# The experts' product turned round and fused with the second product, in 32 steps

### What does this kernel compute?

```python
# x: (2, 8192, 1024); 16 heads of 64, causal local attention over 256 tokens
x = layernorm(x + attention(x), eps=1e-5)
def ffn(hidden_states, Wr, W1, b1, Wo, bo, gamma, beta):   # W1 (8, 1024, 4096), Wo (4096, 1024)
    x = hidden_states.reshape(-1, H)
    router_logits = x @ Wr.T
    expert_idx = jnp.argmax(jax.nn.softmax(router_logits, axis=-1), axis=-1)
    inter = jnp.zeros((x.shape[0], W1.shape[2]), dtype=x.dtype)
    for e in range(E):
        mask = (expert_idx == e)[:, None].astype(x.dtype)
        inter = inter + mask * jax.nn.gelu(x @ W1[e] + b1[e], approximate=False)
    y = inter @ Wo + bo + x
    mu = jnp.mean(y, axis=-1, keepdims=True)
    var = jnp.mean(jnp.square(y - mu), axis=-1, keepdims=True)
    return (y - mu) * jax.lax.rsqrt(var + 1e-12) * gamma + beta
x = layernorm(x + ffn(x), eps=1e-5)
```

### What does the change do?

The first product is turned round: the weights are the stationary operand and the transposed tokens the moving one, so that h comes out transposed, 128 hidden columns by 128 tokens (a window), and is what the second product needs; the bias is added by ScalarE with the GELU. The work runs in 32 steps of 128 hidden columns. A step holds the weights of all experts for these columns (two loads of 1 MB, double-buffered) and computes 23 windows: 8 in which the expert is fixed, read from the ring directly, and 15 whose expert is found at run time and whose weights VectorE copies to one of three buffers first. ScalarE writes the windows one after the other into a compact buffer of h, each over the padding of the one before, so 16 tiles of tokens remain. The second product adds pairs of earlier steps' pieces (a unit: one tile of 128 tokens, two steps) into a float32 sum in SBUF, on VectorE, 8 units in each of the steps 2 to 29; the last four steps' pieces follow after the loop. The residual and the bias are added to the sum by accumulating DMAs. The rows stay sorted to the end, where the store puts them in their places. h is not in DRAM any more, and one block holds the whole program.

```diff
+NDYN = 15
+NSTEP = 32
+NWC = 3
+STEPW = 16384
+PIECE = 2176
+NXB = 6
+NTAB = 37
...
+    def ffn_load(e, s, half):
+        c0 = (s % 2) * STEPW + half * 8192
+        e.dma_start(wring[:, c0:c0 + 8192].bitcast(BF16).rearrange("p (k i) -> p k i", i=2048),
+                    d_w[s, :, half * 4096:(half + 1) * 4096].rearrange("p (k i) -> p k i", i=2048)
+                    ).then_inc(q_w[(s % 2) * 2 + half], 16)
...
+    def p_win(w):
+        c0 = (w % 2) * 512
+        return p2[(w % 4) // 2][:, c0:c0 + 128]
+    p_y = [p2[2 + i][:] for i in range(2)]
...
+    def xg_tile(j):
+        return t_xga[:, j * C:(j + 1) * C] if j < 16 else t_xgb[:, (j - 16) * C:(j - 15) * C]
+    def wait_w(e, s, half):
+        e.wait_ge(q_w[(s % 2) * 2 + half], 16 * (s // 2 + 1))
+    def has_units(s):
+        return 2 <= s < 30
...
     def ffn_sync(e):
...
+        for t in range(NTT):
+            b = t % NXB
+            if t >= NXB:
+                e.wait_ge(s_z2, t - NXB + 1)
+            e.dma_start(t_xb[:, b * C:(b + 1) * C], bcast_src(d_bet, 0, C)).then_inc(q_bt[b], 16)
...
+    def ffn_gpsimd(e):
...
+        e.wait_ge(q_sp[0], 16 * 8)
+        e.wait_ge(q_sp[1], 16 * 8)
+        for s in range(2, NSTEP):
+            w_next(e, s)
+            if s % 2 == 1 and s >= 5:
+                wo_load(e, (s - 1) // 2)
+            if s in (7, 8):
+                e.wait_ge(q_perm, 16)
+                for t in range(8 * (s - 7), 8 * (s - 6)):
+                    e.wait_ge(s_ya, 2 * 16 + t + 1)
+                    e.indirect_dma_start(
+                        t_y[:, t * C:(t + 1) * C], None,
+                        d_x1, IndirectOffsetOnAxis(ap=t_perm[:, t:t + 1], axis=0),
+                        bounds_check=row_top, oob_is_err=True,
+                        compute_op=ALU.add).then_inc(q_y[t], 16)
+            if s in (9, 10):
+                for t in range(8 * (s - 9), 8 * (s - 8)):
+                    e.wait_ge(s_ya, 3 * 16 + t + 1)
+                    e.dma_start(t_y[:, t * C:(t + 1) * C], bcast_src(d_bo, 0, C),
+                                accum_op=ALU.add).then_inc(q_y[t], 16)
+        for t in range(NXB):
+            ffn_x1(e, t, row_top)
+        for t in range(3, NTT + 3):
+            ffn_store(e, t - 3, row_top)
+            if NXB <= t + 3 < NTT:
+                ffn_x1(e, t + 3, row_top)
+        e.wait_ge(q_o, 16 * NTT)
+    def ffn_x1(e, t, row_top):
+        b = t % NXB
+        e.wait_ge(q_bt[b], 16 * (t // NXB + 1))
+        e.indirect_dma_start(
+            t_xb[:, b * C:(b + 1) * C], None,
+            d_x1, IndirectOffsetOnAxis(ap=t_perm[:, t:t + 1], axis=0),
+            bounds_check=row_top, oob_is_err=True, compute_op=ALU.add
+        ).then_inc(q_xb[b], 16)
...
+    def w_next(e, s):
+        e.wait_ge(s_wc, NDYN * (s - 1))
+        e.wait_ge(s_hm, NP * (s - 2) + NE)
+        ffn_load(e, s, 0)
+        ffn_load(e, s, 1)
+    def wo_load(e, g):
+        if g >= 2:
+            e.wait_ge(s_ym, 16 * (g - 1))
+        c0 = (g % 2) * 2048
+        e.dma_start(t_wo[:, c0:c0 + 2048], d_wo[g]).then_inc(q_wo[g % 2], 16)
+    def ffn_store(e, t, row_top):
+        e.wait_ge(s_out, t + 1)
+        e.indirect_dma_start(
+            d_out, IndirectOffsetOnAxis(ap=t_perm[:, t:t + 1], axis=0),
+            t_y[:, t * C:(t + 1) * C], None,
+            bounds_check=row_top, oob_is_err=False).then_inc(q_o, 16)
...
     def ffn_tensor(e):
...
+        ffn_transpose(e, 0)
+        ffn_transpose(e, 1)
+        for s in range(NSTEP):
+            for k in range(NE):
+                if s == 0:
+                    ffn_transpose(e, k + 2)
+                    e.wait_ge(s_xe, k + 1)
+                if k % 4 == 0:
+                    wait_w(e, s, k // 4)
+                c0 = (s % 2) * STEPW + k * 2048
+                ffn_window(e, s, k, wring[:, c0:c0 + 2048].bitcast(BF16))
+                if has_units(s):
+                    for i in range(sum(units_after[:k]), sum(units_after[:k + 1])):
+                        ffn_unit(e, s, i)
+            for d in range(NDYN):
+                if s == 0:
+                    if d + NE + 2 < NP:
+                        ffn_transpose(e, d + NE + 2)
+                    e.wait_ge(s_xe, d + NE + 1)
+                n = NDYN * s + d
+                e.wait_ge(s_wc, n + 1)
+                c0 = (n % NWC) * 1024
+                ffn_window(e, s, NE + d, t_wc[:, c0:c0 + 1024])
+        for t in range(NTT):
+            ffn_last_unit(e, t)
...
+    def ffn_window(e, s, k, w):
+        n = NP * s + k
+        if n >= 4:
+            e.wait_ge(s_gel, n - 3)
+        x = xg_tile(k)
+        for kc in range(NKC):
+            mm = e.matmul(p_win(n), w[:, kc * 128:(kc + 1) * 128], x[:, kc * 128:(kc + 1) * 128],
+                          start=(kc == 0), stop=(kc == NKC - 1))
+        mm.then_inc(s_hm, 1)
+    def piece(s, t):
+        c0 = (s % 4) * 2 * PIECE + t * 256
+        return ht[:, c0:c0 + 256].bitcast(BF16)
+    def ffn_unit(e, s, i):
+        g, t = s // 2 - 1, 8 * (s % 2) + i
+        u = 16 * g + t
+        if t == 0:
+            e.wait_ge(s_gel, NP * (2 * g + 2))
+            e.wait_ge(q_wo[g % 2], 16 * (g // 2 + 1))
+        if u >= 2:
+            e.wait_ge(s_ya, u - 1)
+        elif u == 0:
+            e.wait_ge(s_xe, NP)
+        for half in range(2):
+            for i2 in range(2):
+                c0 = (g % 2) * 2048 + i2 * 1024 + half * 512
+                mm = e.matmul(p_y[u % 2][:, half * 512:(half + 1) * 512], piece(2 * g + i2, t),
+                              t_wo[:, c0:c0 + 512], start=(i2 == 0), stop=(i2 == 1))
+        mm.then_inc(s_ym, 1)
+    def ffn_last_unit(e, t):
+        u = NU + t
+        if t == 0:
+            e.wait_ge(s_gel, NP * NSTEP)
+            e.wait_ge(q_wo[0], 16 * 8)
+            e.wait_ge(q_wo[1], 16 * 8)
+        e.wait_ge(s_ya, u - 1)
+        for half in range(2):
+            for i4 in range(4):
+                c0 = i4 * 1024 + half * 512
+                mm = e.matmul(p_y[u % 2][:, half * 512:(half + 1) * 512], piece(28 + i4, t),
+                              t_wo[:, c0:c0 + 512], start=(i4 == 0), stop=(i4 == 3))
+        mm.then_inc(s_ym, 1)
...
     def ffn_scalar(e):
...
         ffn_evict(e, 0)
+        ffn_evict(e, 1)
+        e.wait_ge(q_b1t, 16)
+        for s in range(NSTEP):
+            for k in range(NP):
+                n = NP * s + k
+                if s == 0 and k + 2 < NP:
+                    ffn_evict(e, k + 2)
+                if k == 0 and s == 1:
+                    e.wait_ge(s_xt, NP)
+                if k == 0 and s >= 4:
+                    e.wait_ge(s_ym, 16 * (s // 2 - 1))
+                e.wait_ge(s_hm, n + 1)
+                if n >= 1:
+                    e.wait_ge(s_gel, n)
+                e.reg_add(to, start[k], ht_at + (s % 4) * 2 * PIECE)
+                h_out = ht[:, bass.ds(at_to - ht_at, 256)].bitcast(BF16)
+                if k < NE:
+                    b0 = (k * NSTEP + s) * 4
+                    b_in = t_b1[:, b0:b0 + 4].bitcast(F32)
+                else:
+                    e.reg_add(bias, boff[k - NE], b1_at + 4 * s)
+                    b_in = t_b1[:, bass.ds(at_bias - b1_at, 4)].bitcast(F32)
+                e.activation(h_out, p_win(n), AF.Gelu, bias=b_in).then_inc(s_gel, 1)
+        for i in range(NTT + 1):
+            if i < NTT:
+                ffn_rstd(e, i, 0, i if i < 1 else 2 * i - 1)
+            if i >= 1:
+                ffn_rstd(e, i - 1, 1, 2 * i if i < NTT else 2 * NTT - 1)
...
+    def ffn_rstd(e, t, second, n):
+        c0 = t * 8 + 4 * second
+        s_mean, s_done, eps = (s_m2, s_r2, 0) if second else (s_m1, s_r1, 1)
+        e.wait_ge(s_mean, t + 1)
+        e.activation(t_junk[:], t_y[:, t * C:(t + 1) * C], AF.Square,
+                     bias=t_st2[:, c0 + 1:c0 + 2],
+                     accum_out=t_st2[:, c0 + 2:c0 + 3]).then_inc(s_sq, 1)
+        e.wait_ge(s_sq, 2 * n + 1)
+        e.activation(t_st2[:, c0 + 3:c0 + 4], t_st2[:, c0 + 2:c0 + 3], AF.Ln, scale=1.0 / C,
+                     bias=t_eps[:, eps:eps + 1]).then_inc(s_sq, 1)
+        e.wait_ge(s_sq, 2 * n + 2)
+        e.activation(t_st2[:, c0 + 3:c0 + 4], t_st2[:, c0 + 3:c0 + 4], AF.Exp,
+                     scale=-0.5).then_inc(s_done, 1)
...
     def ffn_vector(e):
+        e.wait_ge(s_arg, 4 * NTT)
         e.memset(t_oh[:, 16 * NE:17 * NE], 0.0).then_inc(s_oh, 1)
...
+        for s in range(NSTEP):
+            if has_units(s):
+                for i in range(6):
+                    ffn_add(e, s, i)
+                ffn_copy(e, s, 0, woff, addr)
+                ffn_add(e, s, 6)
+                ffn_copy(e, s, 1, woff, addr)
+                ffn_copy(e, s, 2, woff, addr)
+                ffn_add(e, s, 7)
+                for d in range(3, NDYN):
+                    ffn_copy(e, s, d, woff, addr)
+            else:
+                for d in range(NDYN):
+                    ffn_copy(e, s, d, woff, addr)
+        for i in range(NTT + 2):
+            if i < NTT:
```

(263 more changed lines are left out.)

441 lines of the change are left out of this document (85 added, 356 removed).

### What does the profiler show before the change?

One profiled execution on the slowest core, in us unless ns is written; L12 is line 12 of the kernel. 1 busy time (PEld: TensorE's weight loads), 2 busy tenths in 40 slices (PEclk: granted clock), 3 DMA queues, 4 the chain that ended last, 5 costly groups with the idle time before them and its releaser, 6 DMA issues.

```text
span 1546.4 us, 24424 instructions; the slowest of 8 cores (1526.4 to 1546.4 us)
## 1 busy us (share of the span) xinstructions
PE 1189.3 (77%) x7302; PEld 642.1 (42%) x7393; DVE 585.7 (38%) x1259; ACT 462.6 (30%) x1066; POOL 233.2 (15%) x201
## 2 busy tenths in 40 slices
PE   0487889889898866139499788796978739999895
PEld 0364666657566543114133223232322224544452
DVE  0048777787787775100000000000000005676565
ACT  0144544444445432014222212021121202323232
POOL 3010110111101100320001001010100031454341
PEclk9999889888898856559699898897989869999998
DMA  9960110111101290585968898988989882434431
GB/s 155 187 165 16 55 43 29 52 49 40 42 29 43 54 179 14 129 172 167 180 138 149 177 174 171 180 162 179 158 172 174 165 220 76 137 110 134 138 110 55
DMA packets 65083, 184.65 MB, mean 119 GB/s; under 512 B 9964, under 2 KB 34732, under 8 KB 53700
## 3 DMA queue, kind: packets, MB, share of 16 engines
q0 software_dynamic: 17984, 109.88, 39.0%
q1 hardware_dynamic: 46980, 73.21, 14.5%
HBM read 220.64 MB, written 51.31 MB: 176 GB/s over the span
## 4 chain that ended last, share of the span: by engine, by line
DMA 25%; PE 24%; DVE 3%; issue 2%; ACT 2%; POOL 2%; SPq 0%; DVEq 0%; ACTq 0%; POOLq 0%
DMA h_scratch<-hst 18%; PE p L907 12%; PE p L925 8%; DMA xg<-xg_scratch 4%; DMA hg<-h_scratch,sloti 2%; PE p L896 2%; PE p L948 1%; DMA x<-x_scratch 1%; POOL xg_scratch L813 1%; DVE z L1049 1%; DVE z L1047 1%; POOL xbe L849 1%; ACT hst L963 1%; PE p L936 1%; ACT u L983 0%
## 5 line engine op out<-in xcount | busy, mean ns | idle before, releaser
L907 PE MATMUL p<-ring,xgT 128*128 x1435 | 381.6, 410 | 4.8 <-issue 3.1
L1017 DVE COPY hT<-p 128x1024 bf16<-128x1024 bf16 x2 | 1.4, 692 | 620.9 <-PE p L948 620.9
L963 ACT ACTIVATE hst<-p 128x512 bf16<-128x512 f32 x184 | 107.0, 600 | 397.5 <-DMA h_scratch<-hst 207.6
L925 PE MATMUL p<-wo,hT 128*128 128x512 bf16 x995 | 222.3, 380 | 2.6 <-ACT hT L975 1.0
L907 PEld LDWEIGHTS p<-ring,xgT 128*128 128x128 bf16 x1472 | 137.2, 103 | 199.3 <-issue 85.7
L533 ACT ACTIVATE prob<-p_s,nmax 128x384 bf16<-128x384 f32 x256 | 146.4, 577 | 238.0 <-DVE nmax L603 238.0
L925 PEld LDWEIGHTS p<-wo,hT 128*128 128x128 bf16 x1024 | 99.7, 98 | 119.0 <-issue 2.3
L896 PE MATMUL p<-b1p,pick 24*128 24x512 bf16 x184 | 74.9, 407 | 75.1 <-ACT hst L963 59.2
L603 DVE TENSOR_REDUCE nmax<-p_s 128x1 f32<-128x384 f32 x256 | 129.9, 548 | 0.2
L599 DVE TENSOR_TENSOR p_s<-p_s,masks_sb 128x256 f32<-128x256 f32 (+1 forms) x256 | 101.3, 441 | 44.2 <-PE p_s L386 33.5
L224 POOL DMA_DIRECT2D ring<-w_all x64 | 34.1, 536 | 464.4 <-PE p L907 458.3
(11 more groups left out here) (120 smaller groups left out, 1361.2 us busy)
## 6 DMA issues: line engine op xcount, KB each, us to landing
ring<-w_all POOLq DMA_DIRECT2D x64, 1024.0 KB, 24.1
h_scratch<-hst SPq DMA_DIRECT2D x184, 128.0 KB, 12.0
xn<-x_own SPq DMA_DIRECT2D x16, 512.0 KB, 5.6
x_scratch<-xn SPq DMA_DIRECT2D x16, 512.0 KB, 2.8
wo<-w_all POOLq DMA_DIRECT2D x8, 1024.0 KB, 27.3
x<-x_scratch SPq DMA_DIRECT2D x16, 512.0 KB, 5.1
out<-o SPq DMA_DIRECT2D x16, 512.0 KB, 3.0
xg_scratch<-x1b SPq DMA_DIRECT2D x23, 256.0 KB, 22.9
```

What stands on the lines that cost most here:

```text
L907: mm = e.matmul(p_h[g % 6], t_xgT[:, j * C + kc * 128:j * C + (kc + 1) * 128], ring[:, bass.ds(at_addr - RING, 1024)].bitcast(BF16), start ...
L925: mm = e.matmul(p_y[tt % 2][:, half * 512:(half + 1) * 512], t_hT[:, (tt % 2) * FF + ic * 128:(tt % 2) * FF + (ic + 1) * 128], t_wo[:, ic ...
L963: e.activation(t_hst[:, h0:h0 + 512], p_h[g % 6], AF.Gelu).then_inc(s_gel, 1)
```

### How fast was the old version?

| | |
|---|---|
| time, median of 3 runs | 1547.43 us (1540.63 to 1613.36) |
| profiled execution: time, span | 1547.96 us, 1546.4 us |
| PE, PEld, DVE, ACT, POOL busy, share of the span | 77%, 42%, 38%, 30%, 15% |
| TensorE clock granted, mean of core 0 | 0.869 |
| DMA moved, HBM read, HBM written | 184.65 MB, 220.64 MB, 51.31 MB |
| largest share of the chain that ended last | DMA 25% (stores of h 18%), PE 24% |

### Did it help?

Change in run time: -3.4%.

The changed kernel takes 1494.65 us (median of 10 runs, 1490.62 to 1497.64) against 1549.62 us before: a ratio of 0.966, 95% interval 0.963 to 0.968, or about 54 us less. In some runs one die shows a lower granted clock and the time is some per cent longer: the medians given here are over all runs, the ratios over the others alone. The profiled execution has a span of 1492.8 us on its slowest core, against 1546.4 before.

A forecast was written before the change was run, and what follows sets the result against it. Transfers bound the old first product; in the new steps no engine exceeds 20 us, but they take turns. 700 + 40 (first step) + 40 (three without units) + 588 (28 steps) + 90 (last stage) = 1458 us, range 1375 to 1545.

The forecast's parts named there:

- the first step of the prediction: Old kernel's first product: its 58 weight loads and the stores of h bound it, at 0.89 DMA share.
- The 21 us forecast for a step: Each of 28 steps: first eight windows with their adds about 12 us, the 15 copied windows about 9.
- a window: TensorE, 23 per step: eight 128-column matmuls, each with a new weight, 0.49 us a window, 11.2 us a step.
- a weight copy: VectorE, 15 per step: from SBUF about half the 0.69 us of a copy from PSUM, 5 to 10 us together.
- an add: VectorE, 8 per step: near 1.23 us each, 9.8 us a step.
- A GELU: ScalarE, 128 columns with its own wait and address sums: estimated 0.55 us, 12.7 us a step.
- The rival: Weight copies cost VectorE 1.23 us like adds: step 28 us, end about 1655 us; chance of any slower result 0.14.
- the 28 steps: The steps with units of the second product: 21 us each, 588 us together.
- The last stage: After the loop: last sums and both normalisations about 5 us a tile, 80, plus 10 to drain: 90 us.
- The first step: First of the 32 steps, from 700 us: keeps the 40 us of the first pass.
- the other three steps without units: Steps without second-product work: between PE's 11 and the transfers' 15 us each, 40 us together.

### Why was the prediction right, and which terms were off?

**The main cause of the measured 54 us is that the limit which DMA set to the first product is gone.** The old kernel loaded 67 MB of the experts' weights and stored 24 MB of h in that product alone, with the DMA engines busy 0.89 of the time, and TensorE waited; the second product used them at 0.34. With the stores left out, the old kernel fell from 1549.0 to 1422.7 us. The fused kernel spreads the loads over both products' work: in its undisturbed steps the DMA share is 0.60, TensorE is busy 335 of 368 us, and storing h again costs the kernel only 11 us (1506.0 against 1494.7). Two losses of the fused kernel stand against this gain: a burst of transfers cost it 54 us, and its last stage took 115.5 us; both are told below.

**That transfers bound the first product, the first step of the prediction, was right.** How they did so was narrowed by two runs of the old kernel. Twice as many buffers for h gave nothing (1555.0 against 1544.2 us), so it wasn't the few buffers against a long landing time; leaving the stores out gave 126 us. The stores were issued from SyncE's queue and the loads from GpSimd's, and still the chain that ended last has stores landing after 42 us in every chunk from the third on, where the median of all was 12 (start and length of two of them, then the row of all stores):

```profile
831.78 42.55 DMA h_scratch<-hst
...
897.63 42.73 DMA h_scratch<-hst
```
```profile
h_scratch<-hst SPq DMA_DIRECT2D x184, 128.0 KB, 12.0
```

The Trainium skill says in "DMA: Bandwidth & Descriptors", section "Issuing engines are not separate DMA queues", that transfers run on the same 16 DMA engines and interleave, whichever engine starts them; by that rule a second queue brings no room, and the trace agrees: in 500 us of the first product the packets of the two queues took 74.2% and 14.2% of the same 16 engines' time, and the stores landed after 42 us.

TensorE's lighter work (no bias matmuls, no transposes of h) brings little while the transfers bind: with the bias matmuls left out of the old kernel, TensorE was busy 36 us less in the last six chunks and these took 396.8 us in place of 401.9. That kernel took 1525.4 us, with an interval that reaches no change. What the lighter work is worth in the fused kernel, where TensorE nearly sets the pace, no run shows.

**The 21 us forecast for a step was right.** 18 undisturbed steps took 20.4 us each, with a window at 0.45 us where TensorE doesn't wait (0.49 forecast), a weight copy at 0.43 (about half of 0.69 forecast) and an add at 1.22 (1.23). A GELU took 0.37 us, without its wait, where 0.55 with it was estimated. The rival, that a copy costs as much as an add and a step 28 us, did not come true.

**Three other terms were mis-sized, and partly offset one another.**

- The sum had nothing for the accumulating DMAs that bring the residual and the bias into the float32 sum; the 28 steps were put at 588 us and took 626.6. This is the step that failed. 32 such DMAs, issued in four steps in a row, stand in the same queue as the weight loads, whose landing grew from 8.5 to 33.4 us; the steps before 979 us took 55 us more than their due. With the same DMAs spread over 24 steps the kernel took 1440.3 us, 54 less: nearly the whole loss was the burst. Whether the place in the queue made the loads late or the full DMA engines (a share of 1.04 in these steps) stays open, as spreading changes both.
- The last stage, put at 90 us, took 115.5 (1377.3 to 1492.8 us). VectorE's passes over a tile take 5.1 us where nothing waits, as forecast; but VectorE also waited 15.9 us for the gathers of x1, and 12.4 us passed between its last pass and the end, where the sum had 10 us for all that. Without these gathers the stage lasted 100 us in the trace, though the time (1486.1 us) isn't clear of the changed kernel's. In the old kernel this work went on beside the second product; here TensorE has only 42 us to do in it.
- The first step was put at 700 to 740 us, as long as the first pass before. It ended at 705.4: it does a thirty-second of the product, not an eighth, and it began 14 us earlier (first transposes at 657.25 against 671.25 us). The old kernel changed from one block to the next there, and VectorE was idle for 10.2 us just then, as its line by shape shows below; in the changed kernel, which has one block, the same memset starts 0.3 us after the instruction before it. The other 4 us lie ahead of that point.

```profile
L1000 DVE MEMSET oh<- 128x8 bf16 x1 | 0.1, 65 | 10.2 <-PEq L654 10.2
```

The forecast of 1458 us thus missed by -34.6 (first step) + 5.2 (the other three steps without units, 45.2 for 40) + 38.6 (28 steps) + 25.5 (last stage), or 34.8 us before rounding, which leads to the span of 1492.8 us. That the first step, put too long, hid half of the 69 us by which the others were too short is luck.

### What carries over to other kernels?

When a stage is full of transfers and its neighbour has room, mixing the two is worth more than adding buffers: storing h cost 126 us in the full stage, where twice the buffers gave nothing, and 11 in the mixed one, there with fewer bytes in longer rows (16.8 MB in rows of 4 KB, in place of 24 MB in rows of 1 KB). Count every transfer that a fusion adds, and look at what it stands in front of: a burst in the queue of double-buffered loads cost 54 us, and with the same transfers one or two to a step a step took 20.6 us, against 20.4 without any. A last stage that used to run beside matmuls has to be priced by its own engine once it runs alone.

### What did the runs show of the hardware that was not expected?

In the old kernel's first product, with the DMA engines busy 0.89 of the time, doubling the store buffers made the kernel's time 0.8% longer, with longer single waits (11.1 us in place of 7.1). After an idle time of 9 to 21 us, TensorE's first 16 matmuls of 128 columns took 1.86 us, against 1.20 in undisturbed steps; over the four disturbed steps the granted clock averaged 0.80, between its two levels of 1.2 and 2.4 GHz, and 1.00 over the undisturbed ones. So a late load costs its wait and some slower work behind it. And a full DMA share is no sign by itself: in the old kernel without its stores the share was 1.01 while TensorE was busy 276 of 280 us.
